# Making a stack of bfloat16 terms by DMA through a DRAM scratch instead of by TensorE transposes

## The diff under test

A is laid out by adapter and rank (128 rows of 2048) and loaded whole. VectorE splits it into three bfloat16 tiles of 128 x 2048. SyncE stores each to a DRAM scratch and loads it back into the 16 partitions of every place that it has in the stack, all eight adapters at once: three, three and two loads of 512 KB for the three terms. The transposes, their PSUM copies and the copies that repeated terms are gone, and so is the pick of image 1 by ScalarE. The tile that held the terms becomes four tiles z_sb, of which three hold A, its rest and the terms until the first sums need them. In TensorE's order the first up stands behind all products of image 3 and down of image 2; VectorE picks A for images 0 and 1 one after the other once all eight loads have landed.

```diff
...
-def cond_mix_adapter_kernel(nc, x, condition, adapter, mix_w, up_a, down_b, out):
+def cond_mix_adapter_kernel(nc, x, condition, adapter, mix_w, up_a, down_b, a_scratch, out):
 
 
     ALU = mybir.AluOpType
     N, C, T = x.shape
     S, D = mix_w.shape[1:]
-    P, ADAPTERS, CHUNKS, R = up_a.shape
+    P, ADAPTERS, CHUNKS, R = down_b.shape
     TILES = 4
     Q = P // TILES
     TERMS = P // R
@@ -56,7 +28,6 @@
     LEAD = SLOTS + 2
     WHOLE = N - 2
     Y_BANKS = 3
-    PARTS = 2
 
 
     bank_of = [n % Y_BANKS for n in range(SLOTS * GROUPS)]
@@ -92,18 +63,17 @@
         w_all = sb("w_all", [C, S * D])
         w_first = [sb(f"w_first{b}", [C, D]) for b in range(SLOTS)]
         b_all = sb("b_all", [P, ADAPTERS * CHUNKS * R])
-        a_all = sb("a_all", [P, ADAPTERS * CHUNKS, R])
-        a_rest = sb("a_rest", [P, ADAPTERS * CHUNKS, R])
-        a_terms = sb("a_terms", [P, ADAPTERS * CHUNKS, TERMS, R], BF16)
-
-        a_terms_flat = a_terms[:, :, :, :].rearrange("p m j r -> p (m j r)").bitcast(F32)
-        z_sb = [a_terms_flat[:, s * T:(s + 1) * T] for s in range(SLOTS)]
+
+
+        z_sb = [sb(f"z_sb{s}", [P, T]) for s in range(SLOTS)]
+        a_all, a_rest = z_sb[0], z_sb[1]
+        a_terms = [z_sb[2][:, 0:T // 2].bitcast(BF16), z_sb[2][:, T // 2:T].bitcast(BF16),
+                   z_sb[3][:, 0:T // 2].bitcast(BF16)]
         a_stack = sb("a_stack", [P, ADAPTERS, T], BF16)
         w_sel = [sb(f"w_sel{s}", [C, D]) for s in range(2)]
         b_sel = [sb(f"b_sel{s}", [P, CHUNKS * R]) for s in range(2)]
         a_sel = [sb(f"a_sel{s}", [P, T], BF16) for s in range(2)]
         ident = sb("ident", [P, P])
-        ident_bf = sb("ident_bf", [P, P], BF16)
         spread = sb("spread", [P, TERMS, R])
         minus_v1 = sb("minus_v1", [P, 1])
         minus_v2 = sb("minus_v2", [P, 1])
@@ -119,15 +89,14 @@
 
         part_cols, v_cols = v_ps[:, 0:D], v_ps[:, D:2 * D]
 
-        HALF = CHUNKS * D // 2
-        stack_ps = [up_ps[:, h * HALF:(h + 1) * HALF].bitcast(BF16) for h in range(2)]
-
         cond_loaded = sem("cond_loaded")
         adapter_loaded = sem("adapter_loaded")
         w_loaded = sem("w_loaded")
         w_first_loaded = [sem(f"w_first_loaded{b}") for b in range(SLOTS)]
         b_loaded = sem("b_loaded")
-        a_loaded = [sem(f"a_loaded{part}") for part in range(PARTS)]
+        a_loaded = sem("a_loaded")
+        term_stored = [sem(f"term_stored{m}") for m in range(3)]
+        stack_loaded = sem("stack_loaded")
         x_loaded = [sem(f"x_loaded{s}") for s in range(SLOTS)]
         x_rest_loaded = sem("x_rest_loaded")
         z_stored = [sem(f"z_stored{s}") for s in range(SLOTS)]
@@ -135,19 +104,10 @@
         part_cleared = sem("part_cleared")
         built = sem("built")
         filled = sem("filled")
-        first_term = sem("first_term")
-        rest_made = sem("rest_made")
-        second_term = sem("second_term")
-        third_term = sem("third_term")
-        terms_dve = sem("terms_dve")
-        terms_act = sem("terms_act")
-        turned = sem("turned")
-        stacked_dve = sem("stacked_dve")
-        stacked_act = sem("stacked_act")
+        a_split = sem("a_split")
         w_ready = sem("w_ready")
         b_ready = sem("b_ready")
         a_ready = sem("a_ready")
-        a_ready_act = sem("a_ready_act")
         y_made = sem("y_made")
         y_kept = sem("y_kept")
         part_made = sem("part_made")
@@ -160,11 +120,6 @@
 
         block = ctx.enter_context(nc.Block())
 
-        LOT = ADAPTERS * CHUNKS // PARTS
-
-        def lot(part):
-            return slice(part * LOT, (part + 1) * LOT)
-
         @block.sync
         def _(sp):
             def load(b, slot):
@@ -177,13 +132,22 @@
                 sp.dma_start(w_first[b][:, :], mix_w[:, bass.ds(which, 1), :].rearrange("c s d -> c (s d)")
                              ).then_inc(w_first_loaded[b], 16)
 
-            def load_a(part):
-                sp.dma_start(a_all[:, lot(part), :], up_a.rearrange("p a k r -> p (a k) r")[:, lot(part), :]
-                             ).then_inc(a_loaded[part], 16)
+            def store_term(m):
+
+                sp.wait_ge(a_split, (1, 3, 4)[m])
+                sp.dma_start(a_scratch[m, :, :], a_terms[m]).then_inc(term_stored[m], 16)
+
+            def load_stack(m):
+                sp.wait_ge(term_stored[m], 16)
+                for j in range(TERMS):
+                    if A_TERM[j] == m + 1:
+                        sp.dma_start(a_stack[j * R:(j + 1) * R, :, :],
+                                     a_scratch[m, :, :].rearrange("(a r) t -> r a t", r=R)
+                                     ).then_inc(stack_loaded, 16)
 
             def store(b, slot):
                 sp.wait_ge(z_done, b + 1)
-                sp.dma_start(out[b, :, :], z_sb[slot]).then_inc(z_stored[slot], 16)
+                sp.dma_start(out[b, :, :], z_sb[slot][:, :]).then_inc(z_stored[slot], 16)
 
             sp.dma_start(cond_sb[:, :], condition).then_inc(cond_loaded, 16)
             sp.dma_start(x_sb[0][:, :EARLY], x[0, :, :EARLY]).then_inc(x_loaded[0], 16)
@@ -191,14 +155,20 @@
             sp.wait_ge(cond_loaded, 16)
             load_w(0)
             sp.dma_start(x_sb[0][:, EARLY:], x[0, :, EARLY:]).then_inc(x_rest_loaded, 16)
-            load_a(0)
+            sp.dma_start(a_all[:, :], up_a).then_inc(a_loaded, 16)
             load_w(1)
             load(1, 1)
-            load_a(1)
             sp.dma_start(b_all[:, :], down_b.rearrange("p a k r -> p (a k r)")).then_inc(b_loaded, 16)
-            for b in range(2, SLOTS):
-                load_w(b)
-                load(b, b)
+            load_w(2)
+            load(2, 2)
+            store_term(0)
+            load_w(3)
+            load(3, 3)
+            load_stack(0)
+            store_term(1)
+            store_term(2)
+            load_stack(1)
+            load_stack(2)
             sp.dma_start(w_all[:, :], mix_w.rearrange("c s d -> c (s d)")).then_inc(w_loaded, 16)
             for b in range(SLOTS, LEAD):
                 load(b, b % SLOTS)
@@ -247,11 +217,9 @@
                                         pattern=[[-1, P]], channel_multiplier=1).then_inc(built, 1)
 
             nc.gpsimd.memset(ident[:, :], 0.0).then_inc(built, 1)
-            nc.gpsimd.memset(ident_bf[:, :], 0.0).then_inc(built, 1)
+            pool.wait_ge(built, 1)
+            diagonal(ident)
             pool.wait_ge(built, 2)
-            diagonal(ident)
-            diagonal(ident_bf)
-            pool.wait_ge(built, 4)
             first_w(0)
             first_w(1)
             nc.gpsimd.memset(spread[:, :, :], 0.0).then_inc(filled, 1)
@@ -322,9 +290,9 @@
                 return nc.tensor.matmul(up_ps[:, c * D:(c + 1) * D], a_sel[k % 2][:, c * P:(c + 1) * P],
                                         v_terms[k % 2][:, :], start=True, stop=True)
 
-            def up(b, k, picks=None):
+            def up(b, k):
                 pe.wait_ge(v_split, b + 1)
-                pe.wait_ge(a_ready, b if picks is None else picks)
+                pe.wait_ge(a_ready, b + 1)
                 wait(pe, z_done, b)
                 for c in range(CHUNKS):
                     last = up_chunk(k, c)
@@ -332,26 +300,12 @@
 
             def up_by_bank(b, k):
                 pe.wait_ge(v_split, b + 1)
-                pe.wait_ge(a_ready, b)
+                pe.wait_ge(a_ready, b + 1)
                 pe.wait_ge(z_done, banks_before(b))
                 for g in range(GROUPS):
                     for c in range(4 * g, 4 * g + 4):
                         last = up_chunk(k, c)
                     last.then_inc(up_made, 1)
-
-            def turn(a):
-
-                if a % (ADAPTERS // PARTS) == 0:
-                    part = a // (ADAPTERS // PARTS)
-                    pe.wait_ge(terms_dve, part + 1)
-                    pe.wait_ge(terms_act, part + 1)
-                wait(pe, stacked_dve, a - 1)
-                wait(pe, stacked_act, a - 1)
-                for c in range(CHUNKS):
-                    last = nc.tensor.transpose(
-                        stack_ps[a % 2][:, c * P:(c + 1) * P],
-                        a_terms[:, a * CHUNKS + c, :, :].rearrange("p j r -> p (j r)"), ident_bf[:, :])
-                last.then_inc(turned, 1)
 
             def step(b, k, landed):
 
@@ -365,7 +319,6 @@
                 mix(b, k, 3)
 
 
-            pe.wait_ge(built, 4)
             for b in range(2):
                 for g in range(GROUPS):
                     if (b, g) == (0, EARLY // (4 * P)):
@@ -373,33 +326,22 @@
                     mix(b, b, g, 16)
             pe.wait_ge(filled, FILLED)
             pe.wait_ge(part_cleared, 1)
-            turn(0)
-            turn(1)
             down(0, 0)
             mix(2, 2, 0, 16)
             mix(2, 2, 1)
-            turn(2)
-            turn(3)
             total(0)
             mix(2, 2, 2)
-            turn(4)
-            turn(5)
             mix(2, 2, 3)
-            turn(6)
-            turn(7)
```

(113 more changed lines are left out.)

## What the kernel has to compute

```python
# x (64, 128, 2048) f32, condition (64,) in 0..15, adapter (64,) in 3..7
# weights (16, 128, 128), A (8, 2048, 16), B (8, 16, 2048), all f32
x = x + jnp.einsum('bct,bcd->bdt', x, weights[condition])
Bx = jnp.einsum('bni,bri->bnr', x, B[adapter])
x = x + jnp.einsum('bnr,bor->bno', Bx, A[adapter]) * 1.0
```

## Where the time went without the edit

| | |
|---|---|
| time, median of 3 runs | 404.77 us (404.15 to 405.3) |
| span of the profiled execution | 404.4 us |
| TensorE matmul busy | 386.0 us, 95% |
| VectorE busy | 300.0 us, 74% |
| ScalarE busy | 163.2 us, 40% |
| GpSimd busy | 63.3 us, 16% |
| DMA | 137.77 MB, 341 GB/s over the span |
| chain that ended last | PE 89%, DVE 3%, POOL 2%, DMA 2% |

### Its profile

One profiled execution on the slowest core, in us unless ns is written; L12 is line 12 of the kernel. 1 busy time (PEld: TensorE's weight loads), 2 busy tenths in 40 slices (PEclk: granted clock), 3 DMA queues, 4 the chain that ended last, 5 costly groups with the idle time before them and its releaser, 6 DMA issues.

```text
span 404.4 us, 14375 instructions
## 1 busy us (share of the span) xinstructions
PE 386.0 (95%) x5376; PEld 363.3 (90%) x5376; DVE 300.0 (74%) x478; ACT 163.2 (40%) x269; POOL 63.3 (16%) x150
## 2 busy tenths in 40 slices
PE   3899989999999999999999999999999999999992
PEld 3798889999999999999999999999999999999982
DVE  0977777787778777877786777778777877777785
ACT  1675333344334334433443343344334433443440
POOL 1711111111111111111111111111111111111100
PEclk9999999999999999999999999999999999999998
DMA  6984899999999999999999999999999999999837
GB/s 213 421 335 178 307 310 293 370 363 357 370 361 350 340 387 353 348 372 360 361 369 349 355 360 351 362 357 370 378 356 333 350 369 370 359 331 390 356 156 260
DMA packets 20607, 137.77 MB, mean 341 GB/s; under 512 B 2292, under 2 KB 2804, under 8 KB 4340
## 3 DMA queue, kind: packets, MB, share of 16 engines
q1 hardware_dynamic: 20596, 137.64, 94.3%
HBM read 70.52 MB, written 67.11 MB: 340 GB/s over the span
## 4 chain that ended last, share of the span: by engine, by line
PE 89%; DVE 3%; POOL 2%; DMA 2%; issue 1%; SPq 1%; ACT 0%; DVEq 0%; POOLq 0%
PE y_ps L297 55%; PE v_ps L310 15%; PE up_ps L322 15%; PE v_ps L318 4%; DMA w_first<-in_mix_w 1%; POOL spread L266 1%; DVE a_terms L521 1%; PE up_ps L351 1%; DVE a_terms L579 1%; ACT a_stack L433 0%; DVE a_sel L516 0%; DMA cond_sb<-in_condition 0%; SPq L176 0%; DVE v_rest L502 0%; POOLq L233 0%
## 5 line engine op out<-in xcount | busy, mean ns | idle before, releaser
L297 PE MATMUL y_ps<-w_sel,x_sb 128*128 128x128 f32 x2048 | 256.2, 279 | 6.4 <-POOL w_sel L241 6.3
L297 PEld LDWEIGHTS y_ps<-w_sel,x_sb 128*128 128x128 f32 x2048 | 241.6, 194 | 7.2 <-issue 7.0
L422 ACT COPY y_sb<-y_ps 128x512 f32<-128x512 f32 x256 | 150.3, 587 | 222.8 <-PE y_ps L297 222.7
L521 DVE TENSOR_TENSOR a_terms<-y_sb,up_ps 128x2048 f32<-128x2048 f32 x62 | 141.9, 2289 | 50.1 <-PE up_ps L322 50.1
L322 PEld LDWEIGHTS up_ps<-v_terms,a_sel 128*128 128x128 bf16 x1024 | 57.5, 98 | 16.3 <-issue 13.6
L322 PE MATMUL up_ps<-v_terms,a_sel 128*128 128x128 bf16 x1024 | 68.3, 220 | 3.2 <-DVE v_terms L508 2.3
L310 PE MATMUL v_ps<-y_sb,b_sel 128*16 128x128 f32 x2048 | 68.5, 274 | 1.4 <-issue 1.2
L229 POOL TENSOR_TENSOR w_sel<-w_all,ident 128x128 f32<-128x128 f32 x60 | 27.5, 458 | 208.1 <-PE y_ps L297 207.8
L310 PEld LDWEIGHTS v_ps<-y_sb,b_sel 128*16 128x16 f32 x2048 | 50.3, 96 | 9.4 <-issue 1.8
L516 DVE COPY a_sel<-a_stack 128x2048 bf16 x63 | 43.0, 683 | 0.6 <-ACT a_stack L433 0.6
L235 POOL COPY b_sel<-b_all 128x256 f32 x64 | 26.8, 419 | 102.1 <-PE v_ps L310 101.1
(11 more groups left out here) (29 smaller groups left out, 36.7 us busy)
## 6 DMA issues: line engine op xcount, KB each, us to landing
x_sb<-in_x SPq DMA_DIRECT2D x63, 1024.0 KB, 8.3
out_z<-a_terms SPq DMA_DIRECT2D x62, 1024.0 KB, 10.1
out_z<-a_terms SPq DMA_DIRECT2D x8, 256.0 KB, 3.0
a_all<-in_up_a SPq DMA_DIRECT2D x2, 512.0 KB, 7.0
b_all<-in_down_b SPq DMA_DIRECT2D x1, 1024.0 KB, 10.2
w_all<-in_mix_w SPq DMA_DIRECT2D x1, 1024.0 KB, 14.8
x_sb<-in_x SPq DMA_DIRECT2D x1, 768.0 KB, 4.2
w_first<-in_mix_w SPq DMA_DIRECT2D x4, 64.0 KB, 7.2
```

The lines of the kernel that those rows point to most:

```text
L297: last = nc.tensor.matmul(y_ps[bank_of[n]][:, j * D:(j + 1) * D], x_sb[k][:, c * P:(c + 1) * P], w_sel[k % 2][:, :], start=True, stop=True)
L422: nc.scalar.copy(y_sb[k][:, g * BANK:(g + 1) * BANK], y_ps[bank_of[k * GROUPS + g]][:, :]).then_inc(y_kept, 1)
L521: nc.vector.tensor_tensor(z_sb[k], y_sb[k][:, :], up_ps[:, :], ALU.add).then_inc(z_done, 1)
```

## Measured

The edit cost 7.9% of the run time.

| | median | against before |
|---|---|---|
| before | 404.67 us (404.15 to 405.3, 4 runs) | |
| after | 436.63 us (436.11 to 438.16, 4 runs) | 1.079, 95% interval 1.0762 to 1.0817 |

A forecast was written before the change was run, and what follows sets the result against it. The prediction took the loop as bound by TensorE, so any loss at the start stays: 407 us with loads at full rate, plus 28 us for slow loads, less 3 us for overlap, gave 432 us, range 408 to 441.

The forecast's parts named there:

- sum at full rate: Start of the kernel: stack loads at full rate, all in by 37 us, up product of image 2 at 44.3, 407 us in all.
- price of the slow loads: Stack loads before the loop: at about 110 GB/s, eight take 38 us instead of 10, 28 us more with TensorE idle.
- about 436 us by the 104 GB/s of the Trainium skill: Stack loads: alternative sum using the skill's measured rate for partitions 0 to 15, set beside the forecast of 432 us.
- allowance for overlap: Stack loads before the loop: parts of them may overlap, so 3 us come off, giving 432 us.
- gain to be lost: Start on TensorE: without 128 transposes the first up product could start near 31.5 us, a possible gain of 3 to 5.
- strongest way to a faster kernel: Start: full-rate loads overlap products of images 2 and 3, gaining the transposes' time, 402 us; faster was given 4%.

## Review

### Why the prediction was right: the loads into 16 partitions

The forecast was 432 us in a range of 408 to 441, and 436.6 us were measured. Its mechanism was right: slow loads into 16 partitions, with TensorE idle meanwhile. That the number came so close is in part luck: its sum at full rate was 7 us too low, its price of the slow loads 5 us too high, and it took off 3 us for an overlap that isn't seen.

**The main cause was named, its size was a guess.** The changed kernel is 32 us slower mainly because its eight stack loads write 16 neighbouring partitions each and move 117 GB/s with all DMA engines busy. The prediction took 110 GB/s, about a quarter of the full rate, and no row told it so. When the same bytes were written to 128 partitions in the order of the rows, with all stores and waits kept, the loads ran at 379 GB/s and the kernel took 413.9 instead of 436.6 us: 22.7 of the 32 us. Two stretches account for it, in which first SyncE and then VectorE waits. From the issue of the first three loads to the landing of the stores behind them it was 20.98 to 39.12 us against 21.08 to 32.28, and from there to the pick 24.7 us (39.12 to 63.81) against 9.7 (32.28 to 41.94): 6.9 and 15.0 us. The prediction had counted 28 us for this, five more than the runs show.

**It is which partitions, not only how many.** With nothing changed but that the 16 partitions lie 8 apart, the loads moved 216 GB/s and the kernel took 419.9 us (a single run): the place of the partitions alone is worth 16.7 us. The other 6 us up to the run at 379 GB/s came with 128 partitions and rows in order. The Trainium skill (SBUF — State Buffer, the DMA port swizzle) says that a DMA's rate depends on how many of SBUF's 16 ports its partitions reach: by its map 16 neighbours reach 4 and these 16 reach 8, and it measures 104 GB/s for partitions 0 to 15. The traces agree in the order, with 117, 216 and 379 GB/s for 4, 8 and 16 ports, but the loads in 16 groups of 8 partitions, which by the same map reach all 16 too, moved only 233 and 244 GB/s. The prediction set beside its own figure about 436 us by the 104 GB/s of the Trainium skill; worked out with its other terms, this estimate is 437 us without the allowance for overlap and 434 with it.

**The allowance for overlap failed.** The prediction took 3 us off, since parts of the loads might overlap. No overlap is seen. Later loads even touch other partitions, but the stretch with five of them in the queue stayed at 117 GB/s, and the 1 MB load of all mix weights, issued behind them, landed after them, at 66.1 us.

**The sum at full rate was too low by 7 us.** It gave 407 us for loads at full rate; with such loads the kernel took 413.9, and 7.9 us more than before beside it. This rest of the loss is the wait for a stack that comes late even so: the first up product started at 42.77 us, and at 34.19 in before. Two terms were mis-sized, as the trace of that run shows. The stack was to be in by 37 us and was in at 41.9. Of this, SyncE could issue the last five loads at 32.3 us and not at 30.5 (28.5 for the stores and 2 for their landing), after 306 GB/s from 22 to 30 us where the sum had the full rate. From that issue to the pick it then took 9.7 us and not 6.5: the queue had run low while SyncE waited, with 98 GB/s from 30 to 34 us, and it moved 378 from 34 to 42. And from the pick of image 0 to the up product of image 2 it took 9.5 us (41.94 to 51.45) and not 7.3. Of these 2.2 us, 1.6 are two up products of 1.86 us each instead of 1.06, because TensorE, after 7.2 us without work, had a granted clock at the lower level (0.50, 1.2 GHz). The stretch, with the clock third from the end:

```profile
41.00:49.00 8.00, 4.29 (x35) 4.05 (x36) 5.51 (x9) 0.00 (x0) 1.56 (x3) 0.50 1.02 427
```

These are readings; no run removed either alone.

**The gain to be lost was overstated.** The prediction had the first up product ready near 31.5 us without the transposes and called that 3 to 5 us ahead of 34.08, where it is 2.6; 402 us was its strongest way to a faster kernel. It didn't count that the new order puts the down of image 2 and the last two mixes of image 3 ahead of the first up product, which before ran behind it. In the run with full-rate loads TensorE was done with all of them at 35.6 us (the last down product started at 34.52 and took 1.07). Before had finished the same products at 38.1, with the first up product of 1.0 us among them:

```profile
18.01 1.96 PE L351 MATMUL up_ps<-ident_bf,a_terms 128*128 128x128 bf16 x32 [1.32 <-POOL spread L266]
20.16 1.07 PE L310 MATMUL v_ps<-y_sb,b_sel 128*16 128x128 f32 x32 [0.19 <-POOL b_sel L235]
...
34.19 1.06 PE L322 MATMUL up_ps<-v_terms,a_sel 128*128 128x128 bf16 x16
35.18 1.07 PE L310 MATMUL v_ps<-y_sb,b_sel 128*16 128x128 f32 x32
36.17 2.05 PE L297 MATMUL y_ps<-w_sel,x_sb 128*128 128x128 f32 x16
38.06 0.39 PE L318 MATMUL v_ps<-part_sb,spread 128*128 128x128 f32 x2
```

So, like for like, TensorE was only 1.5 us ahead, of the 7.8 us of transposes. The rest was spent around the first down product, in the same full-rate run:

```profile
23.12 1.91 PE L276 MATMUL v_ps<-y_sb,b_sel 128*16 128x128 f32 x32 [5.33 <-POOL b_sel L203]
24.96 2.64 PE L263 MATMUL y_ps<-w_sel,x_sb 128*128 128x128 f32 x16
```

Its first down product began 3 us later than in before, although 2 us of transposes no longer stood ahead of it, and after 5.3 us without work it and the mixes behind it took 1.4 us more (1.91 and 2.64 instead of 1.07 and 2.05). What it waits for is GpSimd's tiles, and these are late: the tile spread was begun at 15.06 us there, at 15.66 in the changed kernel and at 11.96 in before. The changed kernel, then before:

```profile
12.07 1.32 POOL L211 TENSOR_TENSOR w_sel<-w_first,ident 128x128 f32<-128x128 f32 x1 [5.83 <-DMA w_first<-in_mix_w]
...
13.76 1.96 POOL L230 TENSOR_SCALAR_AFFINE_SELECT minus_v<-minus_v 128x1 f32<-128x1 f32 x2
15.66 6.55 POOL L234 TENSOR_SCALAR_AFFINE_SELECT spread<-spread 128x128 f32<-128x128 f32 x8
```

```profile
10.29 0.47 POOL L241 TENSOR_TENSOR w_sel<-w_first,ident 128x128 f32<-128x128 f32 x1 [4.09 <-DMA w_first<-in_mix_w]
...
11.12 0.90 POOL L262 TENSOR_SCALAR_AFFINE_SELECT minus_v<-minus_v 128x1 f32<-128x1 f32 x2
11.96 6.00 POOL L266 TENSOR_SCALAR_AFFINE_SELECT spread<-spread 128x128 f32<-128x128 f32 x8
```

Of the 3.7 us, 1.8 are the later weights of image 1: A is issued in one piece of 1 MB ahead of them, instead of half of it. The other 1.9 are GpSimd's own instructions, which took longer. These too are readings, and no run tested them.

**The round trip was not the main cost, though the chain of waits names it.** The chain, followed back from the last instruction to what released it, puts 16.8 us on the stores of terms 2 and 3. With the wait for them taken away, the last five loads reading the first term's rows instead, the kernel still took 434.6 us with loads into 16 partitions (431.2 to 435.9). With loads into all 128 partitions, rows still 64 KB apart in DRAM, it took 418.7 us without that wait and 419.1 with it. The stores were long because they stood in one queue behind slow loads: behind loads at full rate they landed in 9.9 us.

**The loop passes the loss on.** It has TensorE busy in all of 300 us before and after, as the prediction said, so the delay of 31.4 us stays in the profiled span but for 1.4: before lost these in one longer step at 54 us (7.3 instead of 5.85 us between up products), which the changed kernel doesn't have.

What stays open is which partition each DMA engine writes at a moment. Copies to all 128 partitions described as 16 groups of 8 moved 233 and 244 GB/s, with 64 KB steps in DRAM or with rows read one after the other but for the gaps. If each engine takes a group, all write only half of the ports at a time, since by the same map of the Trainium skill 8 neighbours lie on two ports, and they would be written in order; this is an argument. The Trainium skill (DMA: Bandwidth & Descriptors, the descriptor swizzle) says that a plain copy to 128 partitions is dealt out so that each engine writes one port, which fits the 379 GB/s of the copy in order. The traces don't show it engine by engine.

### What to carry to other kernels

When a DMA writes few partitions, first ask which, and look at GB/s beside the DMA share: here a share of 1 at 117 GB/s was a matter of the partitions written, and not of how much the memory can give. A slow transfer in a shared queue makes everything behind it look slow, so the longest piece of the chain can be the victim; take away the wait for it and see whether the time moves. Before counting a gain from work removed, find what else the waiting product needs, when that arrives, and what the new order puts ahead of it.

### What the runs showed of the hardware

- The same 128 rows of 4 KB copied between the same DRAM scratch and the same 128 partitions ran at 379 GB/s as one run of rows and at 244 GB/s as 16 groups of 8 with a gap between the groups in DRAM. The number of partitions written didn't tell the rate; the description with groups and gaps counted too. With the same description, 16 neighbouring partitions were written at 117 GB/s and 16 that lie 8 apart at 216.
- GpSimd's addition of 128 x 128 took 1.32 us in the changed kernel when it began at 12.07 us, within VectorE's cast of 2048 f32 columns (11.86 to 13.09 us), and 0.45 us when it began at 5.79 us with VectorE idle. The runs don't tell whether the cast was the cause.
- After 26.4 us without work TensorE's granted clock stood at 0.50, and the first up product of 16 matmuls took 1.86 us; from 73.56 us on one took 1.07.
